# Vision tower: the channel-by-token product made once per image and spread through device memory

## The diff under test

G is made once per image: two matmuls (heads 0 to 7, heads 8 to 11) give all heads' rows in a bank's 2 x 196 columns. ScalarE copies the high part, VectorE subtracts it for the low part, and both parts are written to device memory by one transfer of 96 rows and read back by four transfers of 32 rows x 3 x 784 bytes, which put the rows of a pair in the stacked places. P's stack holds its parts in another order and with both head halves as separate columns, so the transposes of a block are eight, not four. The products of G take turns with those of the shared bank in two banks. The leads of pooling, norms and G before an image's first slot grow; the pixel ring has 7 places; ScalarE's pooling writes in place; half of the late class weights are loaded at the end into buffers that are free by then. The setup of the head matrices is rewritten for whole rows of heads.

```diff
-RING = 6
+RING = 7
-HALVE, SUM = -38, -35
-U_SLOT, UT_SLOT, W_SLOT, VAR_SLOT, PN_SLOT, PT_SLOT = -19, -18, -16, -15, -14, -12
+HALVE, SUM = -52, -49
+U_SLOT, UT_SLOT, W_SLOT, VAR_SLOT, PN_SLOT, PT_SLOT = -32, -32, -30, -29, -27, -24
-G_LEAD = 3
+G_SLOT, G_OUT_SLOT, G_IN_SLOT = -17, -15, -9
+G_MEM = 4
...
+    if image_at(s, G_SLOT) is not None:
+        turns.append(("g", image_at(s, G_SLOT)))
...
-M_BEFORE = dict(zip(M_ORDER[1:], M_ORDER))
+M_BEFORE = dict(zip(M_ORDER[2:], M_ORDER))
+M_BANK = {turn: i % 2 for i, turn in enumerate(M_ORDER)}
...
+            def write_g(b):
+
+                sp.wait_ge(g_split, b + 1)
+                wait(sp, g_in[b % 2], 16 * 4 * (b // 2 - G_MEM // 2 + 1))
+                sp.dma_start(g_mem[b % G_MEM, :, :, :], g_parts[0:96, b % 2, :, :]).then_inc(g_out[b % 2], 16)
+
+            def read_g(b):
+
+                sp.wait_ge(g_out[b % 2], 16 * (b // 2 + 1))
+                wait(sp, k1_full, QUADS * (b - 1))
+                for t in range(2):
+                    src = g_mem[b % G_MEM, :, t, :].rearrange("(q r) n -> r q n", q=3)
+                    for r in (64 * t, 64 * t + 32):
+                        dst = g_stack[r:r + 32, b % 2, :].rearrange("r (q n) -> r q n", q=3)
+                        sp.dma_start(dst, src).then_inc(g_in[b % 2], 16)
...
-            def copy_g_hi(u):
-                act.wait_ge(g_full, u + 1)
-                wait(act, g_split, u - 1)
-                a.activation(g_hi[:, u % 2, :], g_ps[:, 0:2 * TOK], ACT.Copy).then_inc(g_hi_set, 1)
+            def copy_g_hi(b):
+                act.wait_ge(g_full, b + 1)
+                wait(act, g_out[b % 2], 16 * (b // 2))
+                a.activation(g_parts[:, b % 2, 0, :], turn_ps("g", b)[:, 0:2 * TOK], ACT.Copy).then_inc(g_hi_set, 1)
...
-            def g_product(u):
-                wait(pe, g_split, u)
...
-                for j in range(2):
-                    pair = (2 * u + j) % PAIRS
-                    ins = mm(g_ps[:, j * TOK:(j + 1) * TOK], a_stack[:, pair * 128:(pair + 1) * 128], p_stack[:, 0, c:c + TOK])
+                for o in range(2):
+                    ins = mm(turn_ps("g", b)[:, o * TOK:(o + 1) * TOK], a_stack[:, o * 128:(o + 1) * 128], p_stack[:, 0, c:c + TOK])
                 ins.then_inc(g_full, 1)
...
             def scores_k0(s):
...
-                pe.wait_ge(g_split, s // 2 + 1)
+                pe.wait_ge(g_in[b % 2], 16 * 4 * (b // 2 + 1))
...
             def p_columns(b):
                 pe.wait_ge(p_tok_set, b + 1)
-                for k in range(NT):
-                    ins = nc.tensor.transpose(m_ps16[:, k * TP:(k + 1) * TP],
-                                              p_tok[:, k, :, :].rearrange("p a c -> p (a c)"), ident16[:, :])
+                for j in range(2):
+                    for k in range(NT):
+                        ins = nc.tensor.transpose(turn_ps16("pt", b)[:, j * BT + k * TP:j * BT + (k + 1) * TP],
+                                                  p_tok[:, k, j, :, :].rearrange("p a c -> p (a c)"), ident16[:, :])
...
-            def split_g(u):
-                dve.wait_ge(g_hi_set, u + 1)
-                wait(dve, k1_full, u - 2)
-                v.scalar_tensor_tensor(g_stack[:, u % 3, :], g_hi[:, u % 2, :], neg_lo[:, 0:1],
-                                       g_ps[:, 0:2 * TOK], ALU.mult, ALU.add).then_inc(g_split, 1)
+            def split_g(b):
+                dve.wait_ge(g_hi_set, b + 1)
+                v.tensor_tensor(g_parts[:, b % 2, 1, :], turn_ps("g", b)[:, 0:2 * TOK], g_parts[:, b % 2, 0, :],
+                                ALU.subtract).then_inc(g_split, 1)
```

More of the change, by code:

```diff
@@ L39 @@
 NQUAD = NIMG * QUADS
-NU = SLOTS // 2
 MT = HID // 128
@@ L216, in vit_tower_kernel, with turn_ps, turn_ps16 @@
         m_ps = bank("m_ps")
-        m_ps16 = m_ps[:, :].bitcast(F16)
+        m_banks = [m_ps, g_ps]
+        def turn_ps(what, n):
+            return m_banks[M_BANK[what, n]]
+        def turn_ps16(what, n):
+            return turn_ps(what, n)[:, :].bitcast(F16)
         ident16 = sb("ident16", [128, 128], F16)
@@ L289, in vit_tower_kernel @@
         st0_flat = st0[:, :, :].rearrange("p a n -> p (a n)")
[L290 to L293, removed]
+        mq_t = st0_flat[:, 0:256].rearrange("p (o c) -> p o c", o=2)
+        mk_diag = st0_flat[:, 256:256 + EMB]
+        own_head = st0_flat[:, 448:448 + EMB]
+        b_attn = st0_flat[0:1, 640:640 + 3 * EMB]
+        setup16 = gelu32[:, :, :].rearrange("p a n -> p (a n)").bitcast(F16)
         x_flat = x_ring[:, :, :].rearrange("p r n -> p (r n)")
@@ L348, in vit_tower_kernel @@
         g_split = sem("g_split")
+        g_out = [sem("g_out0"), sem("g_out1")]
+        g_in = [sem("g_in0"), sem("g_in1")]
         scores_full = sem("scores_full")
@@ L377, in vit_tower_kernel @@
         cls_w_in = sem("cls_w_in")
+        late_in = sem("late_in")
         gate_in = sem("gate_in")
@@ L392, in vit_tower_kernel @@
         CH_BANKS = (g_ps, k1_ps)
-        ATTN = 6
-        CONSTS = 5
+        ATTN = 7
+        CONSTS = 4
         WEIGHTS = 9
-        HEADS_DONE, A_DONE = 20, 26
+        HEADS_DONE, A_DONE = 20, 23
         block = ctx.enter_context(nc.Block())
@@ L443, in _ @@
             for s in range(FIRST_SLOT, LAST_SLOT):
-                n = half_at(s, SUM)
-                if n is not None and n + RING < NHALF:
-                    load_x(n + RING)
+                b = image_at(s, G_IN_SLOT)
+                if b is not None:
+                    read_g(b)
+                b = image_at(s, G_OUT_SLOT)
+                if b is not None:
+                    write_g(b)
+                for late in (0, 1):
+                    n = half_at(s - late, SUM)
+                    if n is not None and by_act(n) == late and n + RING < NHALF:
+                        load_x(n + RING)
                 if s == HEADS_SLOT:
@@ L465, in _ @@
                     sp.dma_start(gate_w, d["gate"].partition_broadcast(128).rearrange("p (n e) -> p n e", e=EMB)).then_inc(gate_in, 16)
+                if s == first_slot(NBLK - 1) + H2_SLOTS[1] + 3:
+                    sp.wait_ge(h2_full, 2 * NBLK)
+                    for i in range(MT // 2):
+                        rows = slice(HID // 2 + 128 * i, HID // 2 + 128 * i + 128)
+                        sp.dma_start(a_out_late[i], d["a_out_t"][rows, :]).then_inc(late_in, 16)
                 if s == first_slot(NBLK - 1) + SUM + 2 * HPB:
@@ L510, in normal_p @@
                                 ALU.mult).then_inc(pn_set, 1)
-                copies = pn[:, :, :].unsqueeze(2).broadcast_to([TP, NT, 4, NCH])
+                copies = pn[:, :, :].unsqueeze(2).broadcast_to([TP, NT, 2, NCH])
                 pool.wait_ge(pn_set, b + 1)
                 wait(pool, pt_full, b)
-                p.tensor_copy(p_tok[:, :, 0:8:2, 0:NCH], copies).then_inc(p_hi_set, 1)
+                for j in range(2):
+                    ins = p.tensor_copy(p_tok[:, :, j, j:8:4, 0:NCH], copies)
+                ins.then_inc(p_hi_set, 1)
                 pool.wait_ge(p_hi_set, b + 1)
-                p.tensor_tensor(p_tok[:, :, 1:8:2, 0:NCH], copies,
-                                p_tok[:, :, 0:1, 0:NCH].broadcast_to([TP, NT, 4, NCH]),
-                                ALU.subtract).then_inc(p_tok_set, 1)
+                for j in range(2):
+                    ins = p.tensor_tensor(p_tok[:, :, j, j + 2:8:4, 0:NCH], copies,
+                                          p_tok[:, :, 0, 0:1, 0:NCH].broadcast_to([TP, NT, 2, NCH]), ALU.subtract)
+                ins.then_inc(p_tok_set, 1)
             def normal_h(b):
@@ L583, in patch_sums @@
                     wait(act, u_tok_set, b - 1)
-                    wait(act, x_summed, halves_before(n, True))
                 for c in range(first, first + ACT_SUMS):
                     k = (n % 2) * HCH + c
-                    ins = a.activation(unused[:, c, :], x_ring[:, n % RING, c * PIX:(c + 1) * PIX], ACT.Copy,
+                    pixels = x_ring[:, n % RING, c * PIX:(c + 1) * PIX]
+                    ins = a.activation(pixels, pixels, ACT.Copy,
                                        accum_out=pooled[:, b % 2, i // 2, k:k + 1])
@@ L631, in _ @@
             for s in range(FIRST_SLOT, LAST_SLOT):
-                u = g_at(s, G_LEAD - 1)
-                if u is not None:
-                    copy_g_hi(u)
+                if image_at(s, G_SLOT + 1) is not None:
+                    copy_g_hi(image_at(s, G_SLOT + 1))
                 if image_at(s, V_SLOT + 1) is not None:
@@ L709, in _, with head_columns @@
             pe.wait_ge(setup_v, 3)
-            mm(g_ps[0:64, 0:EMB], spread[:, :], c_raw[:, :])
-            mm(s_ps[0][:, 0:64], c_cen[:, 0:128], spread[:, :])
-            mm(s_ps[0][0:64, 64:128], c_cen[:, 128:EMB], spread[:, :]).then_inc(setup_p, 1)
+            mm(g_ps[0:64, 0:EMB], spread[:, 0:64], c_raw[:, :])
+            mm(s_ps[0][:, 0:128], c_cen[:, 0:128], spread[:, :])
```

(65 more changed lines are left out.)

106 lines of the change are left out of this document (52 added, 54 removed).

## What the kernel has to compute

```python
pooled = x.reshape(Bb, Cc, n, K, n, K).sum(axis=(3, 5))          # 128 x 12 x 14 x 14
h = jnp.einsum('bcij,ce->bije', pooled, channel_weights)         # 128 x 196 x 192
q, k, v = jnp.split(layernorm(h) @ W_attn.T + b_attn, 3, axis=-1) # 12 heads of 16
att = where(causal, maximum(einsum('bhqd,bhkd->bhqk', q * scale, k), 0.0), 0.0)
h = h + einsum('bhqk,bhkd->bhqd', att, v)
# layernorm, then for tokens 6..195: gelu(x @ fc1.T + b1) @ fc2.T + b2,
# and for tokens 0..5: two routes through "atom" matrices, the better one by a gate
h = h + ffn(layernorm(h))
```

## Baseline

| | before |
|---|---|
| median of 3 runs | 1508.53 us |
| the profiled execution's own time | 1509.63 us |
| its span | 1507.8 us |
| PE busy (matmuls) | 1378.3 us, 91% |
| VectorE, ScalarE, GpSimd busy | 1278.2, 1150.5, 1089.9 us |
| DMA queue q1 | 89656 packets, 339.56 MB, 66.8% of 16 engines |
| 700 to 800 us: PE, VectorE, ScalarE, GpSimd busy; DMA share | 93.56, 90.76, 82.36, 77.34 us; 0.77 |
| 1000 to 1100 us: the same | 94.49, 92.94, 84.27, 81.66 us; 0.77 |
| 1360 to 1380 us: DMA share | 0.02 |

### Profiler output for the unedited kernel

The page is one execution under the profiler, slowest core; times in us unless marked ns, Lnnn a source line. Parts: engine busy times, 40 slices in busy tenths (PEclk is TensorE's granted clock), DMA queues, the critical chain, the costliest instruction groups (busy, mean ns, idle before and its releaser), DMA issues.

```text
span 1507.8 us, 49039 instructions
## 1 busy us (share of the span) xinstructions
PE 1378.3 (91%) x17854; PEld 1050.5 (70%) x17854; DVE 1278.2 (85%) x2751; ACT 1150.5 (76%) x3152; POOL 1089.9 (72%) x1132
## 2 busy tenths in 40 slices
PE   7277999999999999999999999999999999999998
PEld 3145676777777777777777777777777777777687
DVE  3789998999989989989899999999998989987422
ACT  1247888878888888888888888888888888886531
POOL 4466978878878888787887977888878788753410
PEclk9989999999999999999999999999999999999999
DMA  8677776777777777777777777777777767751100
GB/s 314 224 285 253 246 258 218 254 251 245 250 246 256 262 238 242 257 259 259 230 252 249 249 248 241 254 264 234 247 252 257 264 227 253 252 173 35 54 22 16
DMA packets 89892, 342.70 MB, mean 227 GB/s; under 512 B 9897, under 2 KB 37559, under 8 KB 89336
## 3 DMA queue, kind: packets, MB, share of 16 engines
q1 hardware_dynamic: 89656, 339.56, 66.8%
HBM read 318.48 MB, written 19.86 MB: 224 GB/s over the span
## 4 chain that ended last, share of the span: by engine, by line
PE 51%; DVE 20%; ACT 13%; issue 13%; POOL 1%; DMA 1%; DVEq 0%; SPq 0%; ACTq 0%; POOLq 0%
PE f_ps L705 23%; PE y_ps L705 11%; PE s_ps L705 6%; DVE st L1055 5%; DVE g_stack L1049 4%; PE g_ps L705 4%; DVE pooled L1081 3%; PE k_ps L705 3%; ACT unused L587 3%; DVE st L1061 2%; ACT gelu L574 2%; ACT xhat L671 2%; PE m_ps L705 2%; ACT hid L575 2%; ACT p_stack L653 2%
## 5 line engine op out<-in xcount | busy, mean ns | idle before, releaser
L484 POOL TENSOR_TENSOR x_ring<-x_ring 128x768 f32<-128x768 f32 x294 | 535.0, 1825 | 26.6 <-DMA x_ring<-in_x 26.1
L1055 DVE SCALAR_TENSOR_TENSOR st<-s_ps,mask_k 128x392 f32<-128x392 f32 x768 | 425.1, 553 | 37.3 <-PE s_ps L705 36.4
L537 POOL TENSOR_TENSOR hid<-gelu,hid 128x512 f16<-128x512 f32 x294 | 339.5, 1162 | 43.7 <-ACT hid L575 43.6
L705 PE MATMUL f_ps<-w_hi,hid 128*128 128x192 f16 x2352 | 322.7, 246 | 0.7 <-issue 0.7
L705 PE MATMUL f_ps<-w_lo,hid 128*128 128x192 f16 x1176 | 289.2, 246 | 0.0
L1081 DVE TENSOR_REDUCE pooled<-x_ring 128x6 f32<-128x768 f32 x294 | 275.8, 940 | 8.4 <-POOL x_ring L484 8.3
L566 ACT ACTIVATE g_hi<-g_ps 128x392 f16<-128x392 f32 x384 | 190.2, 495 | 116.6 <-PE g_ps L705 115.1
L1049 DVE SCALAR_TENSOR_TENSOR g_stack<-g_hi,neg_lo,g_ps 128x392 f16<-128x392 f16 x384 | 234.7, 611 | 33.4 <-ACT g_hi L566 32.7
L705 PE MATMUL s_ps<-g_stack,p_stack 128*128 128x196 f16 x1536 | 253.9, 251 | 9.8 <-DVE st L1055 8.9
L587 ACT ACTIVATE unused<-x_ring 128x256 f16<-128x256 f32 x588 | 236.4, 410 | 3.7 <-DMA x_ring<-in_x 3.7
L705 PE MATMUL f_ps<-x_hi,w_hi 128*128 128x512 f16 x588 | 224.4, 382 | 5.8 <-ACT hid L575 3.3
(11 more groups left out here) (176 smaller groups left out, 2281.0 us busy)
## 6 DMA issues: line engine op xcount, KB each, us to landing
x_ring<-in_x SPq DMA_DIRECT2D x392, 768.0 KB, 5.8
out<-o_tok SPq DMA_DIRECT2D x49, 384.0 KB, 7.2
x_ring<-in_a_in_t SPq DMA_DIRECT2D x2, 1440.0 KB, 12.2
cx<-xhat SPq DMA_DIRECT2D x124, 4.5 KB
ch<-h_tok SPq DMA_DIRECT2D x124, 4.5 KB
a_out_early<-in_a_out_t SPq DMA_DIRECT2D x1, 1440.0 KB, 18.9
a_out_late<-in_a_out_t SPq DMA_DIRECT2D x1, 1440.0 KB, 20.5
y_t<-in_gate SPq DMA_DIRECT2D x1, 1152.0 KB, 5.7
```

The source lines that it names most:

```text
L484: p.tensor_tensor(w[:, :, 0:PIX // 2], w[:, :, 0:PIX // 2], w[:, :, PIX // 2:PIX], ALU.add).then_inc(x_halved, 1)
L537: p.tensor_tensor(hid[:, b % 2, 1, m, :], gelu32[:, n % GELU_RING, :], hid[:, b % 2, 0, m, :], ALU.subtract).then_inc(hid_set, 1)
L705: return nc.tensor.matmul(o, lhs_t, rhs, start=start, stop=stop)
L1055: v.scalar_tensor_tensor(st0[:, s % S0_RING, :], s_ps[s % 2][:, 0:2 * TOK], 0.0, mask_k0[:, :], ALU.max, ALU.mult).then_inc(relu0_set, 1)
```

## Timing with the edit

Faster: a run takes 5.7% less time than it did.

The changed kernel takes 1422.23 us (median of 4 runs, 1418.1 to 1428.35) against 1508.4 us before on the same chip: a ratio of 0.9431, 95% interval 0.9415 to 0.9446, or 86 us less. The prediction was 1430 us.

A forecast was written before the change was run, and what follows sets the result against it. The prediction took TensorE and VectorE together to bound the kernel where the change acts. Its terms summed as 1508.5 - 44 + 11 - 49 - 15 + 23 - 5 = about 1430 us, range 1388 to 1480.

The forecast's parts named there:

- the forecast's terms for the slots: Row of slots: -44 us TensorE issue, +11 transposes, -49 waiting for VectorE, -15 other waits, -5 early slots.
- TensorE loses 44 us of issue and gains 11.: TensorE: 512 fewer matmuls, 256 x 0.17 = 44 us less issue; four more transposes in 49 blocks, about 11 us more.
- TensorE's 49 us of waiting for VectorE's subtraction go.: TensorE before products of G: its 49 us of waiting should go, as the new product runs seventeen slots ahead.
- A relieved VectorE should shorten other waits by about 15 us.: Waits other than TensorE's for the subtraction: VectorE, losing 256 subtractions (156 us), shortens them by about 15 us.
- the four terms for work and waits: -44 us TensorE issue, +11 transposes, -49 waiting for VectorE's subtraction, -15 other waits.
- The start grows by 23 us, and early slots give 5 back.: Before slot 0, pooling the third block's 24 halves adds 23 us; early slots, paced by VectorE, return perhaps 5.
- The trip costs 177 us of all sixteen engines and fits off the path.: G through memory: 57.8 MB costs some 177 us beside q1's 1007, fits at some 83% of span, latency off path.
- The rival: Image loads: 61,440 new small packets add 346 us of engine time, pixels come late, about 1557 us; slower given 0.13.

## Afterwards

### Why the prediction was right, and where it was right by luck

The time, 1422 us, came out 8 us below the 1430 that were forecast, in the range and on the forecast side. The mechanism was half right, and wrong sizes cancelled, which is luck: from the first scores to the last the kernel gained 88 us where the forecast's terms for the slots add up to 102, and before the first scores it lost 2 us where the forecast had 23.

**The main cause.** Making the channel-by-token product G once per image instead of three times took 256 subtractions off VectorE, 512 matmuls off TensorE and 256 copies off ScalarE, in a row of slots in which TensorE and VectorE wait for each other in turn. VectorE's part is the largest of the two that were put back alone: with only 256 subtractions of 623 ns (159 us) put back, needed by nobody, the changed kernel took 1477.9 us, 56 of the 86 us; VectorE was then busy 386 of 400 us in the middle and had 37% of the chain that ended last, against 5% in the changed kernel. With only the 512 matmuls put back it took 1450.1 us, 28 of the 86. With all three loads put back, none waiting for another, it took 1488.1 us, 66 of the 86, so the shares overlap. The other 20 us, net of 10 us that the trip through memory costs, go with what the loads alone don't restore; that this is the old chain of waits from product to copy to subtraction to the next product was not isolated. The leads, rings, transposes and setup were not seen to bring time: with G made the old way, all of these new, and one bank for the products that share one, the kernel took 1549.5 us, 40 above the kernel before, with 45 us of TensorE's waits for that one bank, where the kernel before has 3. The second shared bank, which came with the change, was not tested apart; with 3 us of waits for the first one, it had little to give before G was moved into it.

**"TensorE loses 44 us of issue and gains 11."** Sound as a load, since weight loads (PEld) fell by 34 us, but not a price in time. The 512 matmuls put back cost 28 us, not 44; part of them fell into time in which TensorE had been idle, which went from 10.4 to 6.8 us of 400 in the middle.

**"TensorE's 49 us of waiting for VectorE's subtraction go."** They went: one wait of 0.6 us is left in the trace after. But a wait that a profile names need not be a gain of the same size. The three loads put back with no product of G waiting for them cost 66 us, so that some 30 (86 and the trip's 10, less 66) are left for the waits and all else.

**"A relieved VectorE should shorten other waits by about 15 us."** This is the step that failed. It is the term for VectorE's load apart from the wait just named, and that load, with no product of G waiting for it, measured 56 us alone. The prediction itself opened with both engines near full (94 and 91 to 93 of 100 us), and then counted VectorE's 156 us, but for that one wait, as a by-product of a sum made on TensorE's row. The sum of the four terms for work and waits, -44 + 11 - 49 - 15 = -97, came near the measured shortening of the slots (88 us from the first scores to the last, some 98 without the trip's 10) because what was too much on TensorE's waits was missing on VectorE's load; both terms are VectorE's lateness as TensorE meets it, and the runs bear out their sum better than the split.

**"The start grows by 23 us, and early slots give 5 back."** The first half was wrong: the first scores began at 72.4 us in place of 70.6. Three blocks had to be pooled before them instead of two, as was said, but the 23 us (44.97 to 68.01) were not the price of a block. At 44.97 us the setup let TensorE go; GpSimd had finished the first block's sums at 31.5 us and finished the second's at 67.9, 36 us later. After the change the three blocks' sums are ready at 32.8, 55.7 and 69.9 us, so that the third comes 2 us after the second did before. From 40 to 80 us the core moved 389 to 405 GB/s, before 248 to 269, and in the first 110 us the pixel loads waited 18 us for VectorE's pooling, before 64. Which of the shorter setup, the longer leads and the larger ring did this was not isolated. The second half was about right: the first twenty slots took 32.1 us before and 26.1 after, 6 us less, where twenty slots of the mean give 2.3.

**"The trip costs 177 us of all sixteen engines and fits off the path."** Right in load, by the measure that it used: the DMA queue q1 rose from 66.8% of 1507.8 us (1007 us) to 83.0% of 1421.0 us (1179 us), 172 us more for 57.9 MB. Per byte that is 16 x 172 us / 57.9 MB = 47.5 ns for each KB, the same as all of the queue before (16 x 1007 / 339.6). Against the run without the trip (68.4% of 1409.4 us, 964 us, for 340.6 MB) it is 215 us, or 60 ns for each KB where the rest costs 45; the runs leave the price between the two. The Trainium skill, page "DMA: Bandwidth & Descriptors", section Specifications, gives 512 bytes as the smallest transfer that runs at line rate; the 784-byte pieces here agree by the first reckoning, and cost a third more than the rest by the second. The rival, a small packet costing half of the mean packet's 180 ns and 1557 us in all, did not come: 71,712 more packets for 172 us are 38 ns each, or 49 by the second reckoning. Nearly right off the path: without the trip the middle is as fast (248 against 247 slots in 400 us), and the whole takes 1411.9 us, 10 less, where the prediction had zero. TensorE waited 17 us for these data in eight waits. Four of them, 9.7 us, came before 110 us, where the queue's share was 0.98 to 1.03; by slot 100 all but 2 us of that was made good. The largest cost that lasted is one wait of 4.6 us near the end of the scores: loads of the class weights, three of them of 1440 KB, had been issued at 1227 to 1231 us, the reads issued behind them at 1234.9 us took 13.4 us to land in place of 4.4, and the lag behind the kernel without the trip grew from 5 to 12 us there.

### What to carry to other kernels

Where two engines are both above 90% busy and wait for each other in order, count what a change takes off each of them, and price each one's relief at its own load, not as a by-product; here the shares of single loads overlapped (28 us for the matmuls, 56 for the subtractions, 66 for both and the copies). The wait that the profile named (49 us) was more than its removal can have brought (some 30), and an experiment that puts the same work back, needed by nobody, tells load from wait. Copies that rebuild a layout can go through device memory off the path when their lead, counted in time and not in slots, covers a write and a read (5.2 and 4.4 us here in the median); look for trouble where other large loads stand in the queue before them (13.4 us for a read here).

### What the runs showed that was not expected

A VectorE operation with both operands in on-chip memory took 931 ns for 452 elements (float32), and GpSimd's fold of pixels beside it 1916 ns in place of 1820; with one operand from PSUM, 384 elements (float16, 32 partitions) took 623 ns and GpSimd's fold 1817. The kernel's own float32 operation with one operand from PSUM takes 555 ns for 392 elements, so the type alone doesn't make the 931. The Trainium skill, page "SBUF — State Buffer", section Who interferes with whom, says that a VectorE instruction with two inputs from this memory contends with a GpSimd instruction that reads it, and one with at most one such input, outside the modes that use two ports, does not; the two runs agree.

With the second of the two banks taken away that G and other small products use in turn, the kernel took 1618.7 us, 196 us more: TensorE, which works in order, waited 92 us for G's subtraction two slots later to give the bank back, and 78 us for the other products that share the bank, where the changed kernel's waits for its two banks are about 9 us.
